# A decoder block on one core: who writes a row of ones, when x is turned, and which queue sends k

### Which function is being tuned?

```python
x = x + attn(layernorm(x), w_qkv, w_o)          # causal, 16 heads of 16
x = x + cross(layernorm(x), ctx, ctx)           # q, k, v reshaped to 8 heads of 32 channels x 256
x = x + ffn(layernorm(x), w1, b1, w2, b2)       # bit-linear 256 -> 1024, gelu, bit-linear 1024 -> 256
```

### What does the change do?

ScalarE writes the two rows of ones of the k stack with one Copy of 4096 elements on 2 partitions, and GpSimd's memset of them is gone; GpSimd's memset of `v_one` waits for the first normalised x in place of the first inverse root. In the start, x is turned between w_q and w_k. The six DMAs of the first half of k of batch 0 are issued by ScalarE, right after it writes k_hi. The scratch of y is stored in the order of its partitions and regrouped as it is read. Some places and fills are set anew.

```diff
@@ PLACES, LAST and FILLS (cut)
-    "q2": (0, 8.5), "ctx_hi": (-4, 6.25), "gelu": (3, 8.7), "sign1": (-1, -0.3)
+    "q2": (0, 9.5), "ctx_hi": (-4, 8.25), "gelu": (3, 9.7), "sign1": (-1, -0.45)
...
-    ('q_w', None, 0): 2, ('k_w', None, 0): 2, ('xt', None, 0): 5, ('q', None, 0): 5, ('v_w', None, 0): 2,
-    ('v', None, 0): 7, ('xt', -1, 1): 1, ('head', -1, 0): 14, ('head', -1, 2): 4, ('head', -1, 3): 2,
+    ('q_w', None, 0): 3, ('xt', None, 0): 10, ('q', None, 0): 4, ('v_w', None, 0): 2, ('v', None, 0): 28,
+    ('head', -1, 2): 5, ('head', -1, 3): 2, ('head', -1, 4): 4, ('head', -1, 5): 2, ('max', -1, 0, 1): 2,
+    ('max', -1, 0, 2): 12,
...
-    start = [("q_w", 0), ("k_w", 0), ("xt", 0), ("q", 0), ("k", 0), ("v_w", 0), ("v", 0)]
+    start = [("q_w", 0), ("xt", 0), ("k_w", 0), ("q", 0), ("k", 0), ("v_w", 0), ("v", 0)]
...
             def y2_store(b):
-                sp.wait_ge(s["y2_hi_ready"], b + 1)
-                sp.dma_start(regrouped(b, 0, "h d c f"),
-                             y2_hi[:].bitcast(F32)).then_inc(s["y2_out"][b], 16)
...
+                for n, (part, ready) in enumerate(((y2_hi, "y2_hi_ready"), (y2_lo, "y2_lo_ready"))):
+                    sp.wait_ge(s[ready], b + 1)
+                    sp.dma_start(scratch[b, n].rearrange("(p c) f -> p c f", c=C), part[:].bitcast(F32)).then_inc(s["y2_out"][b], 16)
...
-                    sp.dma_start(cross("q", b)[g:MAXROW:3].bitcast(F32), regrouped(b, part, "d h c f")).then_inc(s["q2_in"][b], 16)
+                    sp.dma_start(cross("q", b)[g:MAXROW:3].bitcast(F32), scratch[b, part].rearrange("(h d c) f -> d h c f", d=R2, c=C)).then_inc(s["q2_in"][b], 16)
...
-                if name in ("q", "k"):
-                    restack(b, name, 0 if b == 0 else None)
+                if name == "q" or name == "k" and b >= 1:
+                    restack(sp, b, name, 0 if b == 0 else None)
                 if name == "k" and b == 0:
-                    restack(b, "q", 1)
-                    restack(b, "k", 1)
+                    restack(sp, b, "q", 1)
+                    restack(sp, b, "k", 1)
...
             inverse_root(0, 0)
-            pool.wait_ge(s["rstd_ready"], 1)
-            pool.memset(k_own[MAXROW:MAXROW + 2, 0], 1.0).then_inc(s["own_ones_ready"], 1)
-            pool.wait_ge(s["own_ones_ready"], 1)
+            pool.wait_ge(s["y1_ready"], 1)
             pool.memset(v_one[:], 1.0).then_inc(s["v_ones_ready"], 1)
...
+            act.wait_ge(s["ones_ready"], 1)
+            act.activation(k_own[MAXROW:MAXROW + 2, 0].rearrange("p h c t -> p (h c t)"),
+                           ones[MAXROW:MAXROW + 2, 0:1].to_broadcast([2, HC * C * S]), ACT.Copy).then_inc(s["own_ones_ready"], 1)
...
                 elif name == "k":
                     high(b, "k", k_hi, "k_stacked", "k_hi_ready")
+                    if b == 0:
+                        restack(act, b, "k", 0)
```

More of the change, by code:

```diff
@@ L53 @@
 PLACES = {
[L54 to L63, removed]
[3 rows of a table removed]
+    "xt": (-3, -1.35), "q": (-3, 9), "k": (-2, 0.3), "v": (-2, 10), "first xt": (-1, -1.15),
+    "first q": (0, 0.55), "first k": (0, -2), "first v": (-2, 0.95), "self value 0": (-2, 1.8),
+    "self value 1": (-5, 1.5), "self value 2": (6, 5.2), "self value 3": (3, 5.35),
+    "cross value 0": (-4, 4.25), "cross value 1": (-1, 0.9), "cross value 2": (0, 0.55),
+    "cross value 3": (-2, 7.65), "self sums": (-2, 8), "cross sums": (-1, 4.4), "self max 0": (-1, 5.1),
+    "self max 1": (-1, 5.4), "self max 2": (-1, 8.55), "self max 3": (0, 1.9), "cross max 0": (-1, 3.45),
+    "cross max 1": (-1, 8.25), "den": (2, 1.45), "spread": (2, 3), "cross den": (2, -2),
+    "cross spread": (2, 0.75), "proj": (3, 10), "norm2": (4, 7.25), "store2": (4, 9.4), "q2": (0, 9.5),
+    "ctx_hi": (-4, 8.25), "ctx_lo": (-4, 8.3), "ctx_t": (-1, 0.15), "k2": (-3, 3.4), "norm3": (3, -2),
+    "codes": (3, 2.15), "turn1": (3, 7.05), "up": (3, 10), "gelu": (3, 9.7), "peak": (4, 5.25),
[4 rows of a table added]
 }
@@ L70 @@
         ("values", 0), ("turn1", 2), ("peak", 3), ("values", 0), ("norm3", 1), ("den", 0), ("down", 4),
[L71 to L74, removed]
+        ("spread", 0), ("round", 3), ("up", 2), ("sums", 0), ("codes", 1), ("norm3", 0), ("turn1", 1),
+        ("codes", 0), ("peak", 2), ("up", 1), ("gelu", 2), ("round", 2), ("peak", 1), ("turn2", 3),
+        ("turn1", 0), ("down", 3), ("peak", 0), ("round", 1), ("gelu", 1), ("up", 0), ("gelu", 0),
+        ("turn2", 2), ("down", 2), ("round", 0), ("turn2", 1), ("turn2", 0), ("down", 1), ("down", 0)]
 FILLS = {
-    ('q_w', None, 0): 2, ('k_w', None, 0): 2, ('xt', None, 0): 5, ('q', None, 0): 5, ('v_w', None, 0): 2,
-    ('v', None, 0): 7, ('xt', -1, 1): 1, ('head', -1, 0): 14, ('head', -1, 2): 4, ('head', -1, 3): 2,
-    ('head', -1, 4): 3, ('head', -1, 5): 2, ('max', -1, 0, 1): 2, ('max', -1, 0, 2): 3, ('spread', 16, 14): 2,
[3 rows of a table removed]
+    ('q_w', None, 0): 3, ('xt', None, 0): 10, ('q', None, 0): 4, ('v_w', None, 0): 2, ('v', None, 0): 28,
+    ('head', -1, 2): 5, ('head', -1, 3): 2, ('head', -1, 4): 4, ('head', -1, 5): 2, ('max', -1, 0, 1): 2,
[4 rows of a table added]
 }
@@ L375, in prob, with restack @@
             return probs[:, un.u % 2, i * w:(i + 1) * w]
+        def restack(eng, b, name, c=None):
+            if b >= 2:
+                eng.wait_ge(s["t_full"], units[2 * (b - 2) + 1].end)
+            st, of = {"q": q_own, "k": k_own}[name], slice(0, C) if c is None else c
+            done = s[name + "_first"] if c == 0 else s[name + "_stacked"][b]
+            if name == "q":
+                pieces = (("hi", q_hi, (0, 1, 2)), ("mid", q_mid, (3, 4)), ("lo", q_lo, (5,)))
+            else:
+                pieces = (("hi", k_hi, (0, 3, 5)), ("mid", k_mid, (1, 4)), ("lo", k_lo, (2,)))
+            for part, src, rows in pieces:
+                eng.wait_ge(s[f"{name}_{part}_ready"], b + 1)
+                for g in rows:
+                    eng.dma_start(st[g:MAXROW:SPREAD, b % 2, :, of], src[:, of]).then_inc(done, 16)
         block = stack.enter_context(nc.Block())
@@ L397, in k2_stack @@
                     sp.dma_start(cross("k", b)[g:MAXROW:3].bitcast(F32), part[:, b % 2].bitcast(F32)).then_inc(s["k2_in"][b], 16)
[L399 to L412, removed]
             def cross_ones(b):
@@ L419, in cross_ones @@
                              cross("k", 0)[MAXROW:MAXROW + 1].bitcast(F32)).then_inc(s["cross_ones_in"], 16)
-            def regrouped(b, part, order):
-                return scratch[b, part].rearrange("(d h c) f -> " + order, d=R2, c=C)
             def y2_store(b):
-                sp.wait_ge(s["y2_hi_ready"], b + 1)
-                sp.dma_start(regrouped(b, 0, "h d c f"),
-                             y2_hi[:].bitcast(F32)).then_inc(s["y2_out"][b], 16)
-                sp.wait_ge(s["y2_lo_ready"], b + 1)
-                sp.dma_start(regrouped(b, 1, "h d c f"),
-                             y2_lo[:].bitcast(F32)).then_inc(s["y2_out"][b], 16)
+                for n, (part, ready) in enumerate(((y2_hi, "y2_hi_ready"), (y2_lo, "y2_lo_ready"))):
+                    sp.wait_ge(s[ready], b + 1)
+                    sp.dma_start(scratch[b, n].rearrange("(p c) f -> p c f", c=C), part[:].bitcast(F32)).then_inc(s["y2_out"][b], 16)
             def y2_stack(b):
```

### What does the profiler show before the change?

The page is one execution under the profiler, slowest core; times in us unless marked ns, Lnnn a source line. Parts: engine busy times, 40 slices in busy tenths (PEclk is TensorE's granted clock), DMA queues, the critical chain, the costliest instruction groups (busy, mean ns, idle before and its releaser), DMA issues.

```text
span 233.2 us, 5046 instructions
## 1 busy us (share of the span) xinstructions
PE 202.4 (87%) x1800; PEld 145.4 (62%) x1800; DVE 154.1 (66%) x344; ACT 150.6 (65%) x289; POOL 124.0 (53%) x302
## 2 busy tenths in 40 slices
PE   8399599899789999999966987877888998998985
PEld 6188478668567877777754765545554755555664
DVE  2919365654746389667916978987897985772651
ACT  2313644987898658787916635348796979814951
POOL 4940225724743477635612202484586668888881
PEclk9859889999999999999995899999999999999999
DMA  6903434661720064577136656024000000000011
GB/s 167 346 26 79 103 83 118 186 209 49 197 73 3 24 163 110 146 178 178 19 121 174 150 173 184 8 84 138 1 0 1 25 12 14 22 22 4 0 46 48
DMA packets 18637, 21.50 MB, mean 92 GB/s; under 512 B 2434, under 2 KB 15410, under 8 KB 18226
## 3 DMA queue, kind: packets, MB, share of 16 engines
q1 hardware_dynamic: 18612, 21.17, 32.3%
HBM read 8.52 MB, written 3.15 MB: 50 GB/s over the span
## 4 chain that ended last, share of the span: by engine, by line
PE 37%; DVE 20%; POOL 16%; ACT 9%; issue 7%; DMA 5%; SPq 3%; POOLq 0%; DVEq 0%; ACTq 0%
PE ps_g L1065 11%; PE ps_v L1182 5%; PE ps_s L1106 5%; DVE mx L897 5%; PE ps_g L1055 5%; PE ps_t L1133 4%; DVE y L864 4%; POOL sc L540 3%; PE ps_g L1077 3%; DMA ctx_raw<-in_ctx 3%; SPq L412 3%; PE ps_s L1112 2%; ACT probs L726 2%; ACT own_st L732 2%; POOL sc L539 2%
## 5 line engine op out<-in xcount | busy, mean ns | idle before, releaser
L726 ACT ACTIVATE probs<-ps_t 128x384 f32<-128x384 f32 (+1 forms) x96 | 46.4, 531 | 10.9 <-PE ps_t L1133 10.4
L894 DVE TENSOR_REDUCE mx<-ps_s 128x3 f32<-128x384 f32 x64 | 33.0, 551 | 22.0 <-PE ps_s L1112 22.0
L732 ACT ACTIVATE own_st<-ps_g 2x512 bf16<-2x512 f32 x32 | 18.5, 584 | 11.1 <-PE ps_g L1077 10.5
L525 POOL TENSOR_SCALAR_AFFINE_SELECT probs<-probs 128x512 f32<-128x512 f32 x32 | 20.6, 645 | 9.1 <-ACT probs L726 9.1
L1106 PE MATMUL ps_s<-own_st 96*128 96x256 bf16 (+1 forms) x128 | 21.8, 253 | 2.9 <-DMA own_st<-k_lo 2.6
L532 POOL TENSOR_TENSOR rstd<-var_e,root 128x2 f32<-128x2 f32 (+1 forms) x16 | 10.1, 628 | 26.3 <-DVE var_e L859 26.3
L897 DVE TENSOR_REDUCE mx<-ps_s 128x2 fp32r<-128x512 f32 x32 | 21.2, 683 | 1.5 <-PE ps_s L1106 1.3
L600 POOL CAST mx_part<-mx 128x4 bf16<-128x4 f32 x32 | 6.7, 210 | 28.2 <-DVE mx L902 27.4
L1133 PE MATMUL ps_t<-own_st 98*128 98x256 bf16 (+1 forms) x128 | 20.9, 247 | 0.0
L1182 PE MATMUL ps_v<-probs,v_one 128*32 128x256 f32 (+1 forms) x256 | 14.7, 343 | 4.2 <-POOL probs L525 4.2
L1112 PE MATMUL ps_s<-mask,identb 128*128 128x256 bf16 x64 | 18.1, 282 | 0.0
(11 more groups left out here) (147 smaller groups left out, 514.9 us busy)
## 6 DMA issues: line engine op xcount, KB each, us to landing
w_raw<-in_L_ffn_w SPq DMA_DIRECT2D x2, 1024.0 KB, 6.8
early_st<-scratch SPq DMA_DIRECT2D x6, 256.0 KB, 4.2
late_st<-scratch SPq DMA_DIRECT2D x6, 256.0 KB, 3.7
own_st<-k_hi SPq DMA_DIRECT2D x9, 128.0 KB, 2.4
own_st<-q_hi SPq DMA_DIRECT2D x9, 128.0 KB, 2.4
xs<-in_x SPq DMA_DIRECT2D x4, 256.0 KB, 5.6
ctx_raw<-in_ctx SPq DMA_DIRECT2D x8, 128.0 KB, 3.0
scratch<-y_hi SPq DMA_DIRECT2D x4, 256.0 KB
```

Of the source, the lines that this page charges most:

```text
L525: pool.affine_select(out=p, in_=p, compare_op=ALU.is_ge, fill=0.0, base=0, pattern=[[0, 2], [0, C], [1, P]], channel_multiplier=-1).then_i ...
L726: act.activation(prob(un, i), src, ACT.Exp, scale=SCALE1 if un.kind == "self" else SCALE2).then_inc(s["exp_done"], 1)
L732: act.activation(row(un, j), tile[0:2, :].rearrange("p (h t) -> p h t", h=2), ACT.Copy, scale=-1.0).then_inc(gen_free[k % 2], 1)
L894: dve.tensor_reduce(mx[:, un.u % 2, i, :], tile[:, P:512].rearrange("p (n k) -> p n k", n=3), AX.X, ALU.max).then_inc(s["s_free"], 1)
```

### What were the times without the change?

| what | value |
|---|---|
| median of 3 runs | 234.14 us |
| the profiled execution, its time | 234.96 us |
| its span | 233.2 us |
| PE busy | 202.4 us (87%) |
| DVE busy | 154.1 us (66%) |
| ACT busy | 150.6 us (65%) |
| POOL busy | 124.0 us (53%) |
| the chain that ended last: PE, DVE, POOL, ACT | 37%, 20%, 16%, 9% of the span |
| the same: issue, DMA, SP's queue | 7%, 5%, 3% of the span |

### What was predicted before the run?

The prediction took the change to act mainly on the start, a single chain until the first scores at 26.99 us. Terms: -4.8 - 2 + 2 - 1.5 + 0.5 = -5.8 us, so 228.3 us, range 225.0 to 231.2.

### What happened to the run time?

Faster: a run takes 6.0% less time than it did.

The changed kernel takes 221.44 us (median of 4, 220.11 to 223.62) against 234.75 us for the kernel before (median of 4, 233.96 to 237.14). The ratio is 0.940 with a 95% interval of 0.929 to 0.951: 13.3 us faster by the medians, more than twice the 5.8 us that were forecast. The profiled execution is the slowest of the four, 223.62 us; in it the clock granted to TensorE fell for two stretches. Two others ran at full clock from end to end and took 220.6 and 220.1 us.

A forecast was written before the change was run, and what follows sets the result against it.

The forecast's parts named there:

- The memset off GpSimd: Start, first normalised x on VectorE: its two instructions fall from 5.57 us to about 0.73; up to 4.8 us off.
- k on ScalarE's queue: Start, SP's queue: k's six issues run beside q's, the last about 4 us after k_hi instead of 6; -2 us.
- ScalarE's lost time: Start: ScalarE's issues delay v_w, v and the next x, about 1.5 us, and the signs of w1, another half; +2 us.
- x turned ahead of w_k: Start: w_k's turn fills the wait for x_t instead of standing ahead of it; no size of its own.
- ctx_hi behind the exponents: Last self units: ScalarE's 4.9 us wait for ctx no longer stands ahead of the exponents; may give 1.5 us.
- The scratch: Scratch of y in token order: only moves the regrouping from store to load; priced at nothing.
- The added fills: Near the end: the extra fills may cost half a microsecond; +0.5 us.

### Why was the forecast right in direction and too small?

The terms of the forecast added up to -5.8 us; the kernel gained 13.3. The main cause: two stops of TensorE went away, each with some 6 us of half clock (0.50) in or behind it. One came from GpSimd's memset of the ones, with that of `v_one` behind it, beside the first normalised x: with these memsets put back alone, the kernel took 227.78 us in place of 221.44, 6.3 us more. The other came from the store of y into the scratch in HBM. With the old store put back alone the kernel took 224.58 us at best, 4.5 us over the changed kernel's best of 220.11 (7.2 us by the medians, with a lower clock in three of four executions), and the new store alone in the kernel before won 4.5 us (230.7 against 235.19). 6.3 + 4.5 = 10.8 us of the 13.3 measured; no run assigns the other 2.5.

The two profiled executions show where the time went. Of 11.3 us of span, 5.1 lie before the first scores (26.99 against 21.87 us), 0.7 in the self units up to the second batch's store of y, 4.3 from that store to the first exponent of the cross units, and 1.2 behind it.

- **The memset off GpSimd, forecast at -4.8 us.** Right in mechanism. The first normalise went from 5.57 to 0.73 us for its two instructions, and with the ones back on GpSimd it took 5.57 again. Mis-sized by what lay behind it: while TensorE waited 3.38 us for x its clock fell to 0.50, and the 16 matmuls of q and k took 5.30 us in place of 3.69. No term of the sum had the clock. In the kernel with ctx_hi put back, which has the same start and was profiled at full clock, the first scores came at 19.43 us, 7.6 us earlier than before; in the profiled execution of the changed kernel, where the clock fell for a while, 5.1 us earlier.
- **k on ScalarE's queue, -2 us for the queue and +2 us for ScalarE's lost time.** Not contradicted. With k back on SP's queue the kernel took 222.8 us, 1.4 more, and the intervals overlap. The steps are as forecast: at full clock k's last DMA was issued 4.0 us after the start of k_hi in place of 6.0, and w_v, behind ScalarE's issues, was copied at 16.51 us in place of 12.28. One way TensorE waits for k, the other way for w_v.
- **x turned ahead of w_k, not priced.** No run took it back alone. With it and ScalarE's queue for k in place but the memset back, the first scores came at 26.61 us against 26.99 before, so behind the memset the two together gave little.
- **ctx_hi behind the exponents, -1.5 us.** Wrong. With ctx_hi at its early place again the kernel took 219.37 us, no slower. ScalarE's wait of 4.9 us for ctx was read as a matter of order, when its length came from a transfer that landed late.
- **The scratch, "only moves the regrouping from store to load", priced at nothing.** This is the step that failed; the other is the clock, left out of the memset's term. The two orders move the same bytes, but the old store was one DMA whose outermost dimension has 4 steps, and it ran at about two tenths of the engines. From the issue of its second part to the load that waits for it, it took 7.5 us against 2.2 us, and ctx behind it 6.79 us to land against 2.72.

The table shows it, from the issue of the store of y_hi (the high part of y) for the second batch, which falls into the last self units, to the first exponent of the cross units, each kernel in its own timeline (the difference of the two starts):

| kernel | store | ctx_hi | us |
|---|---|---|---|
| before | old | early | 124.18 - 113.20 = 10.98 |
| after | new | late | 114.08 - 107.41 = 6.67 |
| after, old store | old | late | 118.10 - 106.98 = 11.12 |
| after, ctx_hi early | new | early | 111.70 - 104.91 = 6.79 |
| before, new store | new | early | 120.22 - 113.00 = 7.22 |
| before, old rows in four stores | old rows | early | 122.00 - 112.41 = 9.59 |

The store is worth about 4 us at this place, the place of ctx_hi 0.1. The clue was in the profile before: a store of 256 KB for each part, the load back issued 7.5 us after the second part's store, and ctx behind it landed 6.79 us after its issue, where the median of its loads is 3.0 us.

- **The added fills, +0.5 us.** Not seen: from the last reduction of a score to the end it is 221.9 - 175.0 = 46.9 us after and 233.2 - 186.1 = 47.1 us before.

What stays open is how far the two causes add. The executions with the old store put back scatter over 5 us with the clock, so the store's share is 4.5 to 7.2 us, and nothing ran with both causes put back and the rest of the change kept.

The Trainium skill, "DMA: Bandwidth & Descriptors", section "Why a DMA increments its semaphore by 16 and not by 1", says that a DMA from SP or ScalarE runs on the largest number of engines up to 16 that divides the slowest dimension of both its access patterns. By that, the old store with 4 outer steps runs on 4 of 16. The trace agrees: two tenths of the engines in the tail of the store, and with the same rows sent by four stores of 32 partitions each it was four to seven tenths.

### What carries over to other kernels?

Look at a store's outermost dimension before calling two layouts equal: from the issue of a DMA to the issue of what waits for it is a duration to read, and a later transfer that lands late can be the symptom of an earlier one. A long wait in the table of waits asks first why the thing waited for is late, and only then where the waiter should stand. And where an idle stretch of TensorE is followed by a lower granted clock in the stages, removing the idle time pays twice.

### What did the runs show of the hardware?

- A GpSimd memset held a float32 normalise of VectorE until it was over. Before the change the first normalise ended at 9.52 us, 0.15 us after the memset of the ones (9.37), and the second at 11.41, 0.15 us after that of v_one (11.26), though the two take 0.73 us alone. The Trainium skill, "SBUF — State Buffer", section "SBUF: two separate sides", calls the port pair that the two engines share an exclusive lock held for the whole instruction; the trace agrees in the wait, but not in who was first, since VectorE's row starts 0.02 us ahead of the memset's (5.84 and 5.86).
- Not every VectorE instruction was held, and few partitions did not help. In the kernel after, a memset of 2048 elements on one partition (10.53 to 12.33 us) ran beside two of them: the subtraction of q_hi, which reads PSUM, kept its 0.69 us, while the bf16 cast of q_mid, from SBUF to SBUF, took 0.91 us where that of k_mid took 0.43. The cast ended 0.28 to 0.29 us after the memset there, with ctx_hi early, and with k on SP's queue alike.
- A memset's time went by its row and not by its partitions: 2 x 4096 ones took 3.51 us on GpSimd, 128 x 2048 took 1.83 and 1 x 2048 took 1.80. ScalarE wrote the 2 x 4096 ones in 3.61 us, beside VectorE and before other work of its own.
- The same program varies with the clock that it is granted: seven executions of the kernel before went from 232.60 us at a mean clock of 0.985 to 237.88 us at 0.949. The kernel with the new store, the ones on ScalarE and ctx_hi early kept 0.999 or 1.0 in all four and took 218.94 to 220.45 us.
